# A Mamba block on images: the last token group of the first batch planned anew

## The chip, the cores and the metric

One Trainium2 chip, 8 cores, each running the same program on two of the sixteen batches. The metric is the device time of the slowest core in microseconds (us), as the median of several executions; lower is better.

## The reference

Two layers on x of shape (16, 64, 64, 256), all in float32:

```python
x = x + layer0(group_norm(x))      # a gate from a softmax over all pairs of tokens
x = x + mamba(group_norm(x))       # per column j: a sequence of 64 steps

# layer 0, per batch, n = 4096 tokens
x0, x1, x2 = xf @ w1 + b1, xf @ w2 + b2, xf @ w3 + b3
feats = einsum('bn,bnm->bm', x2, softmax(x0[:, :, None] * x1[:, None, :], axis=1))
out = sigmoid(feats) * x

# layer 1, 512 inner channels, 16 states
xc, z = split(x @ W_in.T);  xc = silu(causal_conv4(xc) + conv_b)
dt_in, B, C = split(xc @ W_xproj.T);  dt = softplus(dt_in @ W_dt.T + b_dt)
h[t] = exp(dt[t] * A) * h[t-1] + dt[t] * xc[t] * B[t]      # for each channel and state
y = sum_states(h[t] * C[t]) + xc * D_skip
out = rms_norm((y * silu(z)) @ W_out.T) * ln_w + residual
```

## The kernel before

Each core takes two batches one after the other. A batch of 4096 tokens is cut into 8 groups of 512 tokens (8 columns j of 64 steps). A batch has an opening (softmax of layer 0, then group norm; some 210 us, hardly any data from HBM) and then 8 steps, one for each group, n = 0 to 7 for the first batch and 8 to 15 for the second.

A step is 32 pairs, w = 0 to 31. A pair is one of the 16 states for two of the four blocks of 128 channels, 128 x 1024 elements. For each pair:

- SP loads one row of B and one of C from HBM, each broadcast to 128 partitions (`bcast`, 256 KB each, B three pairs ahead and C two pairs ahead);
- POOL (GpSimd) makes `drive` = u * B (L1322), at most three pairs ahead of the scans;
- ACT (ScalarE) makes the decays, two exponentials into `hbank` in PSUM (L1223), which has two places: pair w waits until pair w-2 has left its place;
- DVE (VectorE) runs the scan (L1526) and, for 22 of the 32 pairs, the product with C (L1534); for the pairs 1, 4, 7, 10, 13, 17, 20, 23, 26, 29 POOL makes that product (L1311) two pairs later, and the scan writes straight into `prod`;
- PE (TensorE) adds the products into `ybank` by transposing matmuls (`sums`, `add_states`, L856); `prod` has four places, so pair w waits for the sums of pair w-4.

Each engine has a queue of its own that it runs in order, and everything else of a step (projections of the next group, output of the previous one) is put at fixed pairs by tables of numbers: `v` counts half pairs, v = 2w or 2w+1. Nothing is reordered by a scheduler.

The last step of a batch (n = 7 and n = 15, `proj` false) has no next group to project, so it has room. It uses tables of its own: `LAST_OUT_*` (the four output tiles of the previous group: PE multiplies, ACT squares and takes the root, DVE scales and adds; all four tiles go through bank `pbank[:, 1]`, so tile i waits until DVE is done with tile i-1), `LAST_YG_ACT` (two copies out of `ybank`), `LAST_RT_ACT` (residual), `LAST_ZSILU_ACT` (`z_silu`, with two table loads around it). In step 7 only (`following` is set), each engine also does `ahead(w, b)`, the preparation of the second batch:

- SP: 16 loads of x (`load_x`, 256 KB each, two for each of 8 chunks, `LOAD_SP`), into the half of `arena` that step 6 used; later the rows (`store_rows`, `spread_rows`);
- PE: turned block q of 16 (four transposes, L588, `TURN_PE`), which needs chunk q // 2; later `GROUP_PE`, `BIAS_PE` and 8 row matmuls for the chunks (`ROWS_PE`, L612);
- ACT: the copy of the turned block with its sum (L935) and the square about a shift with its sum (L950), at `TURN_ACT`; then `moments` (L970 to L978), `deviations` (L987 to L991), `group_norm` (L1001 to L1018), `BIAS_ACT`, `ROWS_ACT` (L1044);
- DVE: extremes and offsets of the softmax at pairs 30 and 31.

A queue that waits in `ahead` holds up what stands behind it: on PE the sums of the pairs, on ACT the exponentials of the next pair.

## Time and profile before

| | us |
|---|---|
| median of 3 executions | 2205.16 (2203.57 to 2216.01) |
| the profiled execution | 2211.92 |
| its span, slowest core (7) | 2210.1 |
| its span, quickest core (4) | 2192.5 |

The profiled execution has a trace of every core; rows are of core 7, the slowest, unless another is named. The time of an execution is 1.8 us above the span of its slowest core here. A row of busy times gives for each engine the time in which it worked, which is not the time in which it was needed: what a wait costs is read from DVE's row of scans, since every pair must pass it. In a window row stand the window and its length, then busy us and count of PE matmul, PE weight load, DVE, ACT and POOL, then the granted TensorE clock (1 is 2.4 GHz, 0.5 is 1.2 GHz), the busy share of the 16 DMA engines (over 1 where packets overlap), and GB/s. A wait row gives who waited for whom, us in total, times, longest.

### The profile page before, as it was taken

The numbers are of one execution on the slowest core, as the hardware profiler recorded it, in microseconds if no ns is written. First come the engines' busy times: TensorE is split into PE (matmuls) and PEld (weight loads), VectorE is DVE, ScalarE is ACT, GpSimd is POOL, SyncE is SP. The second block draws the span as 40 slices with busy tenths as digits, with TensorE's granted clock in tenths as the row PEclk, the third lists the DMA queues.
The fourth block names the chain that finished last, engine by engine and source line by source line (L and its number), as shares of the span: only waits on it lengthen the run. The fifth ranks groups of instructions, "written<-read, shape, count | busy, mean of one in ns | idle before, by whom it ended". The sixth has DMA issues, their size and how long they took to land.

```text
span 2210.1 us, 21609 instructions; the slowest of 8 cores (2192.5 to 2210.1 us)
## 1 busy us (share of the span) xinstructions
PE 1446.6 (65%) x7092; PEld 988.2 (45%) x7092; DVE 2004.8 (91%) x1381; ACT 1481.9 (67%) x2179; POOL 1689.6 (76%) x836
## 2 busy tenths in 40 slices
PE   5000677878787878875760038787878787878655
PEld 2000345555555555554540024555555555555455
DVE  3799599999999999997889977999999999999996
ACT  3797367676767676767769926576776767676753
POOL 0000499999999999997830037999999999999995
PEclk8555898999999999897885559999999999999977
DMA  6100155454555555558640005555655666555552
GB/s 144 49 0 0 46 164 157 165 173 156 164 166 174 157 167 166 174 157 181 169 135 10 0 0 133 163 158 155 181 158 166 167 171 166 160 166 164 171 162 86
DMA packets 171161, 298.45 MB, mean 135 GB/s; under 512 B 20248, under 2 KB 38168, under 8 KB 170024
## 3 DMA queue, kind: packets, MB, share of 16 engines
q1 hardware_dynamic: 171048, 297.07, 46.4%
q8 instruction: 56, 0.92, 0.2%
q14 instruction: 57, 0.47, 0.1%
HBM read 287.46 MB, written 9.54 MB: 134 GB/s over the span
## 4 chain that ended last, share of the span: by engine, by line
DVE 34%; POOL 23%; issue 18%; ACT 10%; DMA 9%; PE 5%; SPq 1%; DVEq 0%; POOLq 0%; ACTq 0%
DVE psum L1526 18%; POOL drive L1322 14%; POOL prod L1311 7%; DVE prod L1526 6%; ACT arena L1064 6%; DVE arena L1404 6%; DMA arena<-bc_rows 4%; DMA bc_rows<-arena 2%; POOL xT L1339 2%; DVE prod L1534 2%; DMA arena<-x 1%; ACT psum L1223 1%; POOL arena L1289 1%; ACT arena L1076 1%; PE psum L612 1%
## 5 line engine op out<-in xcount | busy, mean ns | idle before, releaser
L1322 POOL TENSOR_TENSOR drive<-arena 128x1024 f32<-128x1024 f32 x512 | 1196.6, 2363 | 35.4 <-DMA arena<-bc_rows 29.0
L1223 ACT ACTIVATE psum<-arena,amat 128x512 f32<-128x512 f32 x1024 | 665.1, 682 | 431.1 <-DVE prod L1534 355.0
L1526 DVE TENSOR_TENSOR_SCAN psum<-psum,drive 128x1024 f32<-128x1024 f32 x352 | 804.0, 2284 | 51.3 <-POOL drive L1322 41.5
L856 PE MATMUL psum<-ident,prod 128*128 128x128 f32 x4096 | 580.6, 297 | 298.5 <-DVE prod L1534 292.6
L856 PEld LDWEIGHTS psum<-ident,prod 128*128 128x128 f32 x4096 | 503.0, 153 | 473.2 <-DVE prod L1534 450.0
L1534 DVE TENSOR_TENSOR prod<-psum,arena 128x1024 f32<-128x1024 f32 x352 | 430.2, 1222 | 46.0 <-PE psum L856 9.1
L1311 POOL TENSOR_TENSOR prod<-prod,arena 128x1024 f32<-128x1024 f32 x160 | 376.9, 2356 | 28.3 <-DVE prod L1526 27.6
L1526 DVE TENSOR_TENSOR_SCAN prod<-psum,drive 128x1024 f32<-128x1024 f32 x160 | 364.7, 2280 | 8.3 <-ACT psum L1223 8.1
L1339 POOL TENSOR_TENSOR xT<-xT,arena 128x512 f32<-128x512 f32 x32 | 39.3, 1268 | 376.9 <-DVE arena L1439 376.9
L1404 DVE CUSTOM_DVE_ANT_0 arena<-arena 128x4096 f32<-128x4096 f32 x64 | 280.8, 4422 | 12.9 <-ACT arena L1064 11.4
L1064 ACT ACTIVATE arena<-arena,nm,x1c 128x4096 f32<-128x4096 f32 x64 | 242.7, 3792 | 12.0 <-DVE num L1404 11.9
L643 PE MATMUL psum<-ident,gt 128*128 128x128 f32 x128 | 20.0, 327 | 294.9 <-DVE gt L1433 292.7
L750 PE MATMUL psum<-raw,cdiag 128*128 128x512 f32 x448 | 210.3, 596 | 1.5 <-ACT raw L1131 1.5
L643 PEld LDWEIGHTS psum<-ident,gt 128*128 128x128 f32 x128 | 19.0, 238 | 295.8 <-issue 152.3
L1289 POOL TENSOR_TENSOR arena<-arena 128x512 f32<-128x512 f32 x64 | 81.1, 1279 | 53.2 <-ACT arena L1148 53.2
L804 PE MATMUL psum<-wout,arena 128*128 128x256 f32 x448 | 112.2, 395 | 14.5 <-DVE osb L1482 14.0
L778 PE MATMUL psum<-win,arena 128*128 128x512 f32 x224 | 107.9, 604 | 2.5 <-DVE osb L1482 2.5
L750 PEld LDWEIGHTS psum<-raw,cdiag 128*128 128x128 f32 x448 | 77.7, 191 | 63.4 <-issue 61.4
L742 PE MATMUL psum<-arena,win 128*128 128x512 f32 x224 | 105.4, 593 | 0.0
L804 PEld LDWEIGHTS psum<-wout,arena 128*128 128x128 f32 x448 | 86.0, 198 | 38.4 <-DVE osb L1482 15.7
L849 PEld LDWEIGHTS psum<-ddiag,arena 128*128 128x128 f32 x512 | 78.0, 238 | 17.6 <-ACT arena L1206 8.0
L849 PE MATMUL psum<-ddiag,arena 128*128 128x128 f32 x512 | 81.8, 326 | 5.7 <-ACT arena L1206 3.9
(147 smaller groups left out, 1384.8 us busy)
## 6 DMA issues: line engine op xcount, KB each, us to landing
arena<-bc_rows SPq DMA_DIRECT2D x1024, 256.0 KB, 4.2
arena<-x SPq DMA_DIRECT2D x32, 256.0 KB, 10.0
arena<-x_rows SPq DMA_DIRECT2D x8, 1024.0 KB, 7.4
out<-osb SPq DMA_DIRECT2D x32, 256.0 KB, 4.1
win<-win_t SPq DMA_DIRECT2D x1, 1024.0 KB, 12.1
bc_rows<-arena SPq DMA_DIRECT2D x16, 64.0 KB, 3.8
wout<-wout_t SPq DMA_DIRECT2D x1, 512.0 KB, 4.1
wx<-wxp SPq DMA_DIRECT2D x1, 256.0 KB, 8.8
```

What stands on the lines that cost most here:

```text
L750: mm = nc.tensor.matmul(seq(pbank[:, 0, :]), cdiag[:, i, tap, :], raw[:, i, :, tap:tap + T], start=(tap == 0), stop=(tap == TAPS - 1))
L778: mm = nc.tensor.matmul(pbank[:, 1, :], g2[:, h, i * P:(i + 1) * P], win[:, h, DI:2 * DI], start=(h == 0), stop=(h == CC - 1))
L804: nc.tensor.matmul(bank[:, 0:C], yg[:, yg_slot(q, k), i * P:(i + 1) * P], wout[:, k, :], start=(k == 0), stop=(k == DK - 1))
L849: nc.tensor.matmul(ybank[:, kk, m * P:(m + 1) * P], xc_sb[:, q, k, m * P:(m + 1) * P], ddiag[:, k, :], start=(m == 0), stop=False, skip_gr ...
L856: last = nc.tensor.matmul(ybank[:, kk, m * P:(m + 1) * P], prod[:, w % SLOTS, kk, m * P:(m + 1) * P], ident[:], start=False, stop=(w % NS ...
L1064: nc.scalar.activation(ee[:, i % 2, :], x0b, ACT.Exp, bias=nm[:, 2, i:i + 1], scale=x1c[:, i:i + 1], accum_out=den[:, i:i + 1]).then_inc(s ...
L1223: nc.scalar.activation(hbank[:, w % 2, kk, :], dt_sb[:, q, k, :], ACT.Exp, scale=amat[:, k, s:s + 1]).then_inc(s_da, 1)
L1311: nc.gpsimd.tensor_tensor(pair, pair, c_sb[:, w % 4:w % 4 + 1, :].to_broadcast([P, 2, GT]), ALU.mult).then_inc(s_pp, 1)
L1322: nc.gpsimd.tensor_tensor(drive[:, (n * PAIRS + w) % DRIVES, :, :], u_sb[:, q, 2 * half:2 * half + 2, :], b_sb[:, w % 4:w % 4 + 1, :].to_b ...
L1404: nc.vector.tensor_tensor_reduce(out=ee[:, i % 2, :], in0=ee[:, i % 2, :], in1=x2b, scale=1.0, scalar=0.0, op0=ALU.mult, op1=ALU.add, accu ...
L1526: nc.vector.tensor_tensor_scan(wide(state), wide(decay), wide(drive[:, (n * PAIRS + w) % DRIVES, :, :]), 0.0, ALU.mult, ALU.add).then_inc( ...
L1534: nc.vector.tensor_tensor(prod[:, w % SLOTS, :, :], decay, c_sb[:, w % 4:w % 4 + 1, :].to_broadcast([P, 2, GT]), ALU.mult).then_inc(s_pr, 1)
```

## The change

The tables of step 7 (and, by `LAST_*`, of step 15) get other numbers, and three waits are adapted. The first load of x no longer waits for the last scan of step 6 but for its last exponential, the fifth gets a wait for step 6's last drive; turned block 1 waits for output tile 0, which now comes before it; output tile 1 instead of tile 0 waits for all turned blocks. No instruction is added or taken away.

```diff
-LOAD_SP = (1, 1, 2, 2, 3, 4, 5, 5, 6, 7, 8, 8, 9, 10, 11, 11)
-TURN_PE = (2, 2, 3, 4, 4, 5, 6, 6, 7, 8, 8, 9, 10, 10, 11, 12)
-TURN_ACT = (4, 4, 5, 6, 6, 7, 8, 8, 9, 10, 10, 11, 12, 12, 13, 14)
-
-LAST_RT_ACT = (21, 2)
-LAST_OUT_PE = (30, 38, 43, 50)
-LAST_OUT_ACT = (35, 43, 50, 57)
-LAST_OUT_DVE = (18, 21, 25, 30)
-
-MOMENTS_ACT = 15
-GROUP_PE = (15, 16)
-GROUP_ACT = (17, 18)
-LAST_ZSILU_ACT = 12
-LAST_YG_ACT = (37, 37, 3, 3)
-BIAS_PE = 18
-BIAS_ACT = 20
-ROWS_PE = (19, 20, 21, 22, 24, 25, 26, 27)
-ROWS_ACT = (25, 29)
-ROWS_SP = (25, 29)
-SPREAD_SP = (26, 30)
+LOAD_SP = tuple(range(16))
+TURN_PE = (5, 6, 7, 8, 9, 10, 10, 11, 12, 13, 14, 14, 16, 17, 18, 19)
+TURN_ACT = (6, 7, 8, 9, 9, 10, 11, 12, 12, 13, 15, 15, 18, 18, 19, 19)
+
+LAST_RT_ACT = (2, 20)
+LAST_OUT_PE = (6, 40, 46, 52)
+LAST_OUT_ACT = (8, 42, 48, 54)
+LAST_OUT_DVE = (5, 21, 24, 27)
+
+MOMENTS_ACT = 20
+GROUP_PE = (21, 21)
+GROUP_ACT = (21, 22)
+LAST_ZSILU_ACT = 6
+LAST_YG_ACT = (35, 35, 3, 3)
+BIAS_PE = 23
+BIAS_ACT = 23
+ROWS_PE = (23, 24, 24, 25, 26, 27, 27, 28)
+ROWS_ACT = (26, 29)
+ROWS_SP = (26, 29)
+SPREAD_SP = (27, 30)
...
                             if i == 0:
-                                sp.wait_ge(s_h, n * PAIRS + H_CREDIT)
+                                sp.wait_ge(s_da, n * UNITS)
+                            elif i == 4:
+                                sp.wait_ge(s_db, n * PAIRS + DRIVE_CREDIT)
                             elif i == 8:
...
                         pe.wait_ge(s_dt, n * DK)
                         pe.wait_ge(s_zd, n * DK)
+                        if q == 1:
+                            pe.wait_ge(s_od, (n - 2) * GTILES + (1 + OUT_CREDIT))
...
-                    if i == 0 and following is not None:
+                    if i == 1 and following is not None:
                         pe.wait_ge(s_xtd, following * (NG * CC) + NG * CC)
```

SP's queue at the start of step 7, before (L491 stores an output, L435 is a row of B or C, L503 a load of x):

```order
L491 DMA out<-osb 64x4x256 x2
L435 DMA arena<-bc_rows 128x512 x4
L503 DMA arena<-x 64x4x256 x2
L435 DMA arena<-bc_rows 128x512 x2
L503 DMA arena<-x 64x4x256 x2
L435 DMA arena<-bc_rows 128x512 x2
L503 DMA arena<-x 64x4x256
L435 DMA arena<-bc_rows 128x512 x2
```

and now (L505 is the load of x), a pattern that goes on for 16 pairs:

```order
L493 DMA out<-osb 64x4x256 x2
L435 DMA arena<-bc_rows 128x512 x2
L505 DMA arena<-x 64x4x256
L435 DMA arena<-bc_rows 128x512 x2
L505 DMA arena<-x 64x4x256
```

The sixteen loads stood in 11 pairs, five times two in one; now one stands in each of 16.

ACT's queue in the pairs 3 to 8 of step 7, before (L1176 is `z_silu`, L922 its table load, L935 and L950 a turned block):

```order
L1223 ACTIVATE psum<-arena,amat 128x512 x6
L935 ACTIVATE xT,sums<-psum 128x512 x2
L944 ACTIVATE shift<-sums 128x1
L950 ACTIVATE arena,sums<-xT,shift 128x512
L1223 ACTIVATE psum<-arena,amat 128x512 x2
...
L1176 ACTIVATE arena<-arena 128x2048
L922 ACT_TABLE_LOAD
L935 ACTIVATE xT,sums<-psum 128x512
```

and now (four lines are added to each line number: L1180 is `z_silu`, L939 and L954 a turned block, L1186 output tile 0):

```order
L1227 ACTIVATE psum<-arena,amat 128x512 x4
L1180 ACT_TABLE_LOAD
L1180 ACTIVATE arena<-arena 128x2048
L926 ACT_TABLE_LOAD
L1227 ACTIVATE psum<-arena,amat 128x512 x2
L1186 ACTIVATE sqj,ssq<-psum 128x256
...
L1227 ACTIVATE psum<-arena,amat 128x512 x4
L939 ACTIVATE xT,sums<-psum 128x512
```

`z_silu` stood in pair 6, in front of two turned blocks; it now stands in pair 3, and the first turned block in pair 6.

PE's queue in the pairs 18 to 27 of step 7, before (L600 is the bias, L612 a chunk's row matmul, L804 half an output tile, L856 the sums):

```order
L600 MATMUL psum<-gn,w3r 12x1 x2
L804 MATMUL psum<-wout,arena 128x256 x4
L808 MATMUL psum<-ident,arena 128x128 x2
L612 MATMUL psum<-xT,w3s 12x512 x2
L856 MATMUL psum<-ident,prod 128x128 x16
L612 MATMUL psum<-xT,w3s 12x512 x2
L856 MATMUL psum<-ident,prod 128x128 x8
L804 MATMUL psum<-wout,arena 128x256 x2
```

and now, from pair 23 on:

```order
L604 MATMUL psum<-gn,w3r 12x1 x2
L616 MATMUL psum<-xT,w3s 12x512 x2
L860 MATMUL psum<-ident,prod 128x128 x8
L616 MATMUL psum<-xT,w3s 12x512 x6
L860 MATMUL psum<-ident,prod 128x128 x16
L808 MATMUL psum<-wout,arena 128x256 x4
L812 MATMUL psum<-ident,arena 128x128 x2
L616 MATMUL psum<-xT,w3s 12x512 x2
L860 MATMUL psum<-ident,prod 128x128 x8
L616 MATMUL psum<-xT,w3s 12x512 x6
```

The eight row matmuls stood in the pairs 19 to 27, mostly one at a time between sums; they now stand in 23 to 28, three of them in a row twice.

## Rows read from the trace of the kernel before

**Rows 1.** Span of the slowest core, with its granted TensorE clock.

```profile
core 7: 2210.1 us, clock 0.857
```

**Rows 2.** Windows, core 7: steps 6 and 7, cut at pair 17, and step 15 from there.

```profile
901.90:959.30 57.40, 48.75 (x244) 33.09 (x243) 56.30 (x39) 36.55 (x63) 57.07 (x28) 0.94 0.58 183
959.30:1006.40 47.10, 36.67 (x182) 24.38 (x180) 45.89 (x28) 36.49 (x54) 45.54 (x23) 0.93 0.50 147
1006.90:1083.30 76.40, 43.02 (x244) 38.70 (x242) 55.05 (x33) 53.26 (x131) 58.63 (x28) 0.75 0.92 193
1083.30:1137.20 53.90, 43.16 (x204) 26.98 (x205) 48.30 (x38) 26.12 (x60) 39.55 (x17) 0.88 0.57 185
2140.30:2191.20 50.90, 32.48 (x168) 28.53 (x167) 47.73 (x34) 21.81 (x42) 41.72 (x18) 0.73 0.41 125
```

**Rows 3.** Windows, core 0: step 7, the same cut.

```profile
1004.20:1071.80 67.60, 43.44 (x244) 39.59 (x242) 55.02 (x34) 53.12 (x131) 58.45 (x28) 0.75 0.94 215
1071.80:1124.70 52.90, 42.95 (x203) 27.00 (x204) 48.03 (x36) 26.11 (x60) 39.90 (x18) 0.88 0.58 176
```

**Rows 4.** Waits, 1006.9 to 1083.3: us in total, times, longest.

```profile
PE psum L588 <- DMA arena<-x: 26.6, 8, 6.8
POOL drive L1322 <- DMA arena<-bc_rows: 15.7, 8, 3.4
...
DVE psum L1526 <- ACT psum L1223: 8.2, 4, 4.4
DVE prod L1526 <- ACT psum L1223: 7.4, 3, 3.3
```

**Rows 5.** Windows inside the loads of x: core 7, then core 0.

```profile
1022.00:1056.00 34.00, 19.90 (x104) 18.26 (x105) 19.49 (x11) 26.58 (x59) 22.99 (x12) 0.70 1.08 200
...
1020.00:1054.00 34.00, 21.21 (x115) 19.65 (x116) 24.34 (x14) 28.23 (x62) 28.20 (x14) 0.70 1.09 227
```

**Rows 6.** Loads of x in step 7, issue to landing; the page's issues.

```profile
DMA to landing us min/median/max: 9.6/13.3/17.3
...
arena<-bc_rows SPq DMA_DIRECT2D x1024, 256.0 KB, 4.2
```

**Rows 7.** Timeline of ACT: start, us, line, what. Pairs 5 to 7.

```profile
1032.28 1.28 ACT L1176 ACT_TABLE_LOAD   x1
...
1036.80 0.60 ACT L935 ACTIVATE xT<-psum 128x512 f32<-128x512 f32 x1
...
1038.09 0.58 ACT L935 ACTIVATE xT<-psum 128x512 f32<-128x512 f32 x1
```

**Rows 8.** Timeline of ACT: `moments`, `group_norm`, each with its neighbour.

```profile
1073.54 0.19 ACT L970 ACTIVATE gt<-sums 128x8 f32<-128x8 f32 x1
...
1075.94 1.29 ACT L1223 ACTIVATE psum<-arena,amat 128x512 f32<-128x512 f32 x2
...
1085.62 0.41 ACT L1001 ACTIVATE lnv<-psum,gs 128x1 f32<-128x1 f32 x2
...
1088.95 2.51 ACT L1223 ACTIVATE psum<-arena,amat 128x512 f32<-128x512 f32 x4
```

**Rows 9.** PE by form, 1083.3 to 1137.2: busy, mean ns.

```profile
L856 PE MATMUL psum<-ident,prod 128*128 128x128 f32 x116 | 16.5, 302 | 0.0
L612 PE MATMUL psum<-xT,w3s 128*12 128x512 f32 x32 | 15.1, 594 | 0.0
L804 PE MATMUL psum<-wout,arena 128*128 128x256 f32 x24 | 7.8, 473 | 4.3 <-DVE osb L1482 4.3
```

**Rows 10.** Timeline of PE: three sums at either clock.

```profile
1067.84 2.78 PE L856 MATMUL psum<-ident,prod 128*128 128x128 f32 x24
...
1076.42 4.44 PE L856 MATMUL psum<-ident,prod 128*128 128x128 f32 x24
```

**Rows 11.** Waits in step 7 from pair 17 on.

```profile
DVE prod L1534 <- PE psum L856: 3.4, 1, 3.4
```

**Rows 12.** Timeline of DVE, step 15, pair 27.

```profile
2176.62 1.23 DVE L1534 TENSOR_TENSOR prod<-psum,arena 128x1024 f32<-128x1024 f32 x1 [2.48 <-PE psum L856]
```

## The prediction

> **What bounds the kernel now.** I first look at the spans: core 7 is the slowest [rows 1], and an execution takes 1.8 us more than its span (2211.92 against 2210.1). Then I compare windows of steps that do the same work. Step 6 needs 57.4 us from the scan of pair 0 to that of pair 17 and 47.1 us from there to its last product [rows 2]; DVE is busy for 56.3 and 45.9 us of these, POOL for 57.1 and 45.5 us. So an ordinary step is bound by DVE, with POOL hardly a microsecond behind, and nothing is to be had there. Step 7 runs the same pairs without a projection, yet needs 76.4 and 53.9 us [rows 2], on the quicker core 0 67.6 and 52.9 us [rows 3]. These are 10 to 19 us lost in the first part and some 6 to 7 in the second. The reader should see in the same rows that DVE's busy time hardly differs: all of it is waiting.
>
> The waits of the first part name the releasers [rows 4]: PE waits 26.6 us for loads of x in 8 waits, POOL 15.7 us for rows of B and C, and DVE 8.2 + 7.4 us for exponentials of ACT, which itself stands behind turned blocks that PE delivers late. Behind all of them is the DMA: in the middle of the loads its engines are busy at a share of 1.08 and 1.09 and move 200 GB/s on core 7 and 227 on core 0 [rows 5]. A load of x takes 13.3 us to land (9.6 to 17.3), while a row takes 4.2 us in the run of the kernel [rows 6]. That is a full queue, and I take those two rates as its capacity with loads of x in the mix.
>
> **Loads of x and turned blocks.** The last load of chunk c stood at most one pair ahead of its turned block, for five chunks in the same pair; now it stands 4, 4, 4, 3, 3, 3, 3 and 3 pairs ahead. A pair takes 57.4 / 17 = 3.4 us, so the lead grows from 0 to 3 us to 10 to 14 us. Against a landing of 9.6 to 17.3 us that takes away most of PE's 26.6 us; what remains is a few us on core 7, which PE can give, since DVE asks for sums only four pairs later.
>
> But the bytes stay. Until pair 17 the queue has to bring 17 pairs of two rows and 16 loads, 50 transfers of 256 KB or 13.1 MB. At 227 GB/s that takes 57.7 us, at 200 GB/s 65.5 us. This is the floor for the first part, where scan work alone would need 57.4 less some 1.3 us, as two of the three output tiles go elsewhere (a tile is scaled and added by DVE in about 0.5 us more a pair). Core 0 then is at 57.7 instead of 67.6 us, core 7 at 65.5 instead of 76.4: 9.9 and 10.9 us. Rows now queue evenly behind one load instead of two, but they still queue, and POOL has no slack to absorb it, so I give back 1 us: **10 us gained**. The bounds: if the DMA stays as late as it is, no gain at all; if its capacity grows as the mix thins, 76.4 - 56.1 = 20 us on core 7 and 11.5 on core 0.
>
> The Trainium skill ("DMA: Bandwidth & Descriptors", section Bandwidth) gives each core about half of its HBM domain when both stream, some 358 GB/s. By that, 13.1 MB would be an estimated 37 us and no floor at all, and the first part would come out at scan speed. The trace disagrees: 200 to 227 GB/s with the engines full [rows 5].
>
> **z_silu and the earlier output tile.** `z_silu` with its two table loads takes 1036.80 - 1032.28 = 4.5 us [rows 7], a turned block with its square 1.29 us [rows 7], and in pair 6 they stood together: 7.1 us in front of the exponentials of pair 7, part of DVE's 15.6 us for ACT. In pair 3 nothing else stands by it. ACT has until the scan of pair 4, about 7.1 us after its exponentials of pair 3, for 1.29 + 4.5 + 1.29 = 7.1 us: at worst 0.1 us late. Output tile 0 in pairs 3 to 5 is the place where steps with a projection have it, and costs the same there as in pair 18. The added wait of turned block 1 for it holds PE until DVE's end of pair 5; the sums behind it come about 1.5 us later, with four places of products between. Zero, and if that cover were gone 1.5 us once.
>
> **Moments, group norm and bias, pairs 18 to 23.** These were spread over pairs 12 to 20 and now stand behind four turned blocks. From its exponentials of pair 18 through pair 22, ACT has 5 x 1.29 = 6.5 us of exponentials, 4 copies and 5 squares (1.29 a pair of them, so 5.9), `moments` 2.4 and `group_norm` 3.3 [rows 8], output tile 1 and `deviations` together 1.8: 19.9 us. DVE does those five pairs in 2 x 2.2 + 3 x 3.6 + 0.5 = 15.7 to 16.9 us. ACT can be two pairs ahead, which hides part. Followed pair by pair, the scans of 20 and 21 come 1.1 and 1.5 us late. The pairs 17 to 20 had a delay of about 1 us for the same group norm before, so the net cost is 1.6 us. From above it is bounded by the whole excess, 4 us, from below by -1, the old delay gone.
>
> **Row matmuls, pairs 23 to 28.** PE has there 8 chunks (15.1 us for eight [rows 9]), two output tiles (7.8 / 3 plus the residual's transposes, 2.4 each at full clock) and the sums of 7 pairs (0.93 each, 2.78 / 3 [rows 10]): 15.1 + 4.8 + 6.5 = 26.4 us against 19.5 us of DVE. Four places of products hide about 7. What shows is ACT: its copy of the second four chunks in pair 29 waits for the last chunk from pair 28, and the exponentials of pair 30 stand behind it, some 2.2 us late; output tile 3 adds 0.9. PE also stands idle in pair 21, waiting for ACT's deviations. Before, right behind the wait for the same statistics, three sums took 4.44 instead of 2.78 us [rows 10], a ratio that speaks for the lower of its two clock levels (1.2 GHz) for most of it; that adds up to 2 us. On the other side the 3.4 us that DVE waited for sums at pair 27 [rows 11] go: there tile 3 waited on PE for tile 2 in the same pair, now it has two pairs between; and the late spread of rows around pair 30 goes, some 1 to 2 us. Together with the part above I get 54 to 55 us for the second part instead of 53.9 and 52.9: **1 us lost**, between -5 (48.5 us, all waits gone) and +7.
>
> **Step 15.** It uses the same tables for its output tiles. DVE waits 2.48 us for sums there, in pair 27 [rows 12], for the same reason as in step 7, and nothing is put in its place, since `ahead` does not run. Its second part takes 50.9 us [rows 2] with four tiles, and step 6's 47.1 with one. The wait goes: **2.5 us gained**. The opening of the second batch starts when DVE's last product and offsets are through, and moves with them; it hides nothing of the gain.
>
> **Sum.** 10 - 1 + 2.5 = 11.5 us. The profiled execution would come to 2211.9 - 11.5 = 2200.4, the median of the runs shown, 2205.2, to 2193.7. I predict **2194 us**.
>
> **Rivals.** (1) *The queue stays the bound*: bytes do not shrink and each late row goes straight to POOL. For it: the share of 1.08 lasts through the first part (0.92 over all of it [rows 2]), and the new demand, 3 x 256 KB in 3.4 us, is 231 GB/s, above both rates. Against it: the old plan asked for the same bytes in fewer pairs. The first part gains half, 5 us: 2199. (2) *All waits go*: with fewer loads in the mix the capacity rises and the second part's estimates are too dark. First part 13, second part 3, step 15 2.5: 18.5 us, 2187. (3) *Slower*: PE falls behind for good in pairs 23 to 28. If the idle time of pair 21 leaves it at the lower clock level, the 26.4 us become 26.4 x 4.44 / 2.78 = 42 us against 19.5 us of scans; with 7 hidden, 15.7 us of stall and the opening later by it, in place of the 3 I counted. Then 2194 + 13 = 2207, slower than before. It decides from a PE load of about 38 us on, where the stall eats the gain. Against it: in the second part before, the mean clock was 0.88 [rows 2] with waits of 3 us in it. (4) *The change does nothing*: if DVE's first part were bound by ACT alone, the moved loads would only swap waits; then only step 15 gains, 2203.
>
> **Chances.** Forecast 0.55, covering 2190 to 2198; rival 1 0.16, rival 2 0.16, rival 3 0.08, rival 4 0.05. A difference under 1% (22 us) can hardly be told from none by a measurement of this kernel, and every case but the far ends of rivals 2 and 3 lies within it. The range, 2184 to 2205, leaves out rival 3 and a part of rival 2. Faster by over 1% (below 2183.1): 0.06; within 1%: 0.93; slower: 0.01.
>
> **What would show it.** In the profile after: the first part of step 7 at 57 to 60 us on quick cores and about 65 on a core of 200 GB/s; PE's waits for x under 8 us; DMA share near 1 in that whole part and not only up to pair 14; ACT late for the scans of pairs 20 and 21; the second part at 52 to 56 us with the wait in pair 27 replaced by one around 30; step 15 shorter by 2.5 us. The prediction is wrong if PE's clock stays near 0.5 from pair 21 on, or if POOL's waits for rows grow beyond 15.7 us.

## The result, and the profile after

| | before | after |
|---|---|---|
| median of 20 runs, us | 2207.89 | 2201.40 |
| lowest and highest, us | 2202.01 to 2227.46 | 2193.86 to 2208.38 |
| the profiled execution's own time, us | 2211.92 | 2193.86 |
| mean span of its eight cores, us | 2200.2 | 2187.5 |

The ratio of after to before is 0.9968 with an interval of 0.9953 to 0.9984: about 7.1 us gained, between 3.5 and 10.4. I had forecast 11.5. The direction was right and 2201.4 lies in the range of 2184 to 2205, but the size was too large by more than the interval allows.

The two profiled executions differ by 18 us, far more than the medians. That of before lay 4 us above its median and that of after is the lowest of its 20 runs. A single pair of profiles overstates this change, so below I read stretches of step 7 and step 15 rather than spans, and as means over the eight cores where a number carries an argument. In the profile of before the cores 0 to 3, and in that of e7 the cores 4 to 7, were granted a lower clock over the whole execution than the other four (0.83 against 0.86, 0.79 against 0.86); of before all eight are used, since its second part of step 7 takes 51.7 us on either four, of e7 the cores 0 to 3 alone.

The spans by core of after:

```profile
core 0: 2179.1 us, clock 0.866
...
core 2: 2192.1 us, clock 0.867
...
core 7: 2191.1 us, clock 0.862
```

The windows of core 7 that answer to [rows 2] and [rows 5]: step 7 to the scan of pair 17, from there to its last product, inside the loads, and step 15 from pair 17. The columns are as there: window, length, busy time (and instructions) of PE, PE's weight loads, DVE, ACT and POOL, the granted clock, the DMA share and GB/s.

```profile
1006.70:1068.60 61.90, 38.21 (x234) 34.17 (x232) 55.62 (x35) 45.43 (x95) 55.25 (x27) 0.83 1.03 223
1068.60:1124.20 55.60, 44.39 (x217) 29.96 (x216) 47.91 (x34) 34.06 (x97) 43.00 (x19) 0.86 0.68 184
...
1022.00:1056.00 34.00, 19.45 (x115) 17.89 (x114) 29.39 (x18) 25.82 (x62) 31.66 (x17) 0.80 1.07 230
...
2124.10:2172.30 48.20, 30.39 (x166) 27.08 (x165) 47.24 (x32) 21.05 (x41) 41.64 (x18) 0.76 0.44 133
```

The first part fell from 76.4 to 61.9 us on core 7. Inside the loads DVE is now busy for 29.39 of 34 us, where it was 19.49 before [rows 5]; the DMA engines are as full as before (1.07), but move 230 GB/s instead of 200. That is core 7, which was the slowest of before's eight: in the same window, 1022 to 1056 us, the eight cores moved 200 to 243 GB/s before, 229 in the mean, and 208 to 230 after, 221 in the mean. So the queue does not move more in a microsecond than it did. What changed on every core is how long it is full: the share over the whole first part is 0.92 in the mean before and 1.05 after. Step 15 from pair 17 on fell from 50.9 to 48.2 us. The second part of step 7 rose from 53.9 to 55.6.

Core 0, the quick one of [rows 3], in its first part:

```profile
999.90:1059.80 59.90, 37.49 (x234) 34.31 (x234) 55.23 (x35) 45.38 (x95) 55.58 (x27) 0.82 1.04 231
```

The waits of core 7 in the first part answer to [rows 4] (us in total, times, longest):

```profile
POOL drive L1326 <- DMA arena<-bc_rows: 6.4, 7, 2.6
...
PE psum L592 <- DVE osb L1486: 5.7, 1, 5.7
...
PE psum L592 <- DMA arena<-x: 3.9, 2, 2.8
...
DVE psum L1530 <- POOL drive L1326: 2.5, 3, 1.5
...
DVE psum L1530 <- ACT psum L1227: 2.3, 2, 1.6
```

PE's wait for loads fell from 26.6 to 3.9 us, POOL's for rows from 15.7 to 6.4, and DVE's for exponentials from 15.6 to 2.3. PE waits 5.7 us once for DVE's output tile 0, the wait that the change adds, and DVE shows no wait for PE in this part. The landing of a load of x, which was 9.6, 13.3 and 17.3 us [rows 6], is now:

```profile
DMA to landing us min/median/max: 7.3/10.0/11.9
```

In the second part of step 7, core 7:

```profile
POOL drive L1326 <- DMA arena<-bc_rows: 6.7, 3, 5.3
...
ACT raw L1048 <- PE psum L616: 5.6, 2, 3.9
...
DVE psum L1530 <- ACT psum L1227: 4.7, 3, 2.3
...
ACT b3s L1042 <- PE psum L604: 3.1, 1, 3.1
...
PE psum L663 <- ACT gs L995: 2.4, 1, 2.4
```

DVE's wait of 3.4 us for sums at pair 27 [rows 11] is gone. Its own timeline shows what it waits for now; these are the scans of pairs 20, 21, 24 and 30, and the first reduction of the extremes, each with its wait in brackets:

```profile
1078.64 2.29 DVE L1530 TENSOR_TENSOR_SCAN prod<-psum,drive 128x1024 f32<-128x1024 f32 x1 [0.61 <-ACT psum L1227]
...
1082.27 2.30 DVE L1530 TENSOR_TENSOR_SCAN psum<-psum,drive 128x1024 f32<-128x1024 f32 x1 [1.34 <-ACT psum L1227]
...
1094.44 2.30 DVE L1530 TENSOR_TENSOR_SCAN psum<-psum,drive 128x1024 f32<-128x1024 f32 x1 [2.28 <-ACT psum L1227]
...
1115.16 2.30 DVE L1530 TENSOR_TENSOR_SCAN psum<-psum,drive 128x1024 f32<-128x1024 f32 x1 [1.05 <-ACT psum L1227]
...
1120.30 0.27 DVE L1389 TENSOR_REDUCE ext<-x01t 32x1 f32<-32x128 f32 x1 [1.48 <-DMA x01t<-x_rows]
```

In step 15, the place of [rows 12], the scan and product of pair 27 now stand without a wait (between them DVE scales output tile 3):

```profile
2155.30 2.27 DVE L1530 TENSOR_TENSOR_SCAN psum<-psum,drive 128x1024 f32<-128x1024 f32 x1
...
2157.86 1.21 DVE L1538 TENSOR_TENSOR prod<-psum,arena 128x1024 f32<-128x1024 f32 x1
```

The stretches as means over eight cores (of e7 over cores 0 to 3), of every kernel profiled here (us). "First" is scan 0 to scan 17 of step 7, "second" from there to the end of its last scan, split at pairs 23 and 28. The next two columns are PE's waits for x and POOL's for rows in the first part; the last is step 15 from scan 17.

| kernel | first | second (17-23, 23-28, 28-31) | PE, x | POOL, rows | step 15 |
|---|---|---|---|---|---|
| before | 69.4 | 51.7 (20.3, 18.5, 12.9) | 20.4 | 8.9 | 49.1 |
| after | 61.6 | 53.3 (21.2, 17.5, 14.6) | 5.3 | 6.3 | 46.7 |
| e11: after again | 61.5 | 53.9 (21.2, 17.8, 14.9) | 5.9 | 5.8 | 46.7 |
| e1: loads as before | 65.6 | 55.0 (21.2, 17.9, 15.9) | 0.0 | 9.1 | 46.7 |
| e2: after, half of x | 57.8 | 54.4 (21.2, 18.1, 15.0) | 0.0 | 0.9 | 46.7 |
| e3: before, half of x | 62.2 | 51.2 (20.3, 18.1, 12.8) | 4.5 | 0.8 | 48.8 |
| e4: before, late tiles | 68.7 | 51.6 (21.2, 17.9, 12.5) | 18.6 | 7.4 | 47.1 |
| e5: z_silu late | 62.8 | 54.1 (21.3, 17.9, 14.9) | 6.3 | 7.1 | 46.7 |
| e6: all one earlier | 64.0 | 56.7 (20.8, 22.4, 13.4) | 11.8 | 6.7 | 47.0 |
| e7: row chain earlier | 61.4 | 54.9 (21.2, 17.9, 15.8) | 4.7 | 4.7 | 46.7 |
| e8: PE filled | 62.5 | 52.4 (21.3, 16.2, 14.9) | 5.6 | 7.1 | 46.7 |
| e9: half the row matmuls | 61.5 | 53.4 (21.3, 18.2, 13.9) | 5.2 | 5.6 | 46.7 |
| e10: fill and split | 61.2 | 51.5 (21.3, 16.2, 14.0) | 5.2 | 5.5 | 46.7 |

After against before: -7.8, +1.6 and -2.4 us, 8.6 gained in all. One piece of work crosses the cuts: output tile 0 moved from pair 18 to pair 5. Step 15 up to scan 17 grew by it from 56.7 to 57.0 us, so this step gains 2.1 us as a whole, and in step 7 a like 0.3 us stands in the first part instead of the second. The sum is then 8.3. The mean span fell by 12.7; the other 4 us lie ahead of step 7 and between the steps, where the two kernels do the same, and where the start of step 7 in the profiles of all these kernels spreads from 1002.9 to 1008.0 us. I take them for scatter, and the timed runs (7.1) agree with the 8.3.

The first part differs much between the cores of one profile: 65.5 to 76.4 us before, 58.1 to 64.5 after. Its means repeat better than that (69.4 and, in e4, where it is unchanged, 68.7; 61.6 and 61.5), but I read no difference of under 1 us from them.

### The profile page after: what moved, and what is told of

It reads as the page before. It is cut to its first block, busy times and chain, and to the rows that moved or that the text cites. A ratio compares the mean times of both kernels' runs of the same rounds, so it can differ in the third digit from the quotient of the medians.

```text
span 2192.1 us, 21609 instructions; the slowest of 8 cores (2179.1 to 2192.1 us)
## 1 busy us (share of the span) xinstructions
PE 1436.5 (66%) x7092; PEld 979.2 (45%) x7092; DVE 2004.3 (91%) x1381; ACT 1482.3 (68%) x2179; POOL 1689.3 (77%) x836
## 4 chain that ended last, share of the span: by engine, by line
DVE 38%; POOL 21%; issue 20%; ACT 10%; DMA 5%; PE 5%; SPq 1%; DVEq 0%; POOLq 0%; ACTq 0%
DVE psum L1530 21%; POOL drive L1326 12%; DVE prod L1530 7%; ACT arena L1068 6%; POOL prod L1315 6%; DVE arena L1408 6%; DMA arena<-bc_rows 2%; DVE prod L1538 2%; POOL xT L1343 2%; DMA bc_rows<-arena 1%; PE psum L616 1%; POOL arena L1293 1%; ACT psum L1227 1%; DVE arena L1497 1%; ACT arena L1080 1%
## 5 line engine op out<-in xcount | busy, mean ns | idle before, releaser
L1408 DVE CUSTOM_DVE_ANT_0 arena<-arena 128x4096 f32<-128x4096 f32 x64 | 280.8, 4422 | 14.5 <-ACT arena L1068 13.0
L647 PE MATMUL psum<-ident,gt 128*128 128x128 f32 x128 | 20.3, 331 | 295.8 <-DVE gt L1437 293.9
L754 PEld LDWEIGHTS psum<-raw,cdiag 128*128 128x128 f32 x448 | 77.2, 190 | 62.8 <-issue 60.9
L808 PEld LDWEIGHTS psum<-wout,arena 128*128 128x128 f32 x448 | 84.3, 194 | 20.8 <-issue 11.5
```

What stands on the lines that cost most here:

```text
L754: mm = nc.tensor.matmul(seq(pbank[:, 0, :]), cdiag[:, i, tap, :], raw[:, i, :, tap:tap + T], start=(tap == 0), stop=(tap == TAPS - 1))
L808: nc.tensor.matmul(bank[:, 0:C], yg[:, yg_slot(q, k), i * P:(i + 1) * P], wout[:, k, :], start=(k == 0), stop=(k == DK - 1))
L1408: nc.vector.tensor_tensor_reduce(out=ee[:, i % 2, :], in0=ee[:, i % 2, :], in1=x2b, scale=1.0, scalar=0.0, op0=ALU.mult, op1=ALU.add, accu ...
```

## The experiments

Three theories stood at the outset: the lead of the loads over their turned blocks made the gain; the rate at which loads and rows share the DMA queue made it; or it came from what moved on ACT. For the second part: ACT, PE, PE's clock, or the DMA queue.

**e1, the loads back at their old pairs**, everything else as after:

```diff
-LOAD_SP = tuple(range(16))
+LOAD_SP = (1, 1, 2, 2, 3, 4, 5, 5, 6, 7, 8, 8, 9, 10, 11, 11)
```

> The kernel after with the sixteen loads of x at their old pairs (11 pairs, five times two in one); turned blocks and all else stay late. Mean over the cores of step 7's first part (scan 0 to scan 17): 69.4 us before, 61.6 after. Theory 'lead' (turned blocks waited for x, nothing else counts): the leads only grow, so it stays at 61 to 62 us and PE's waits for x fall from 5.3 to under 1 us. Rival 'rate' (too many bytes at a time make the rows of B and C late for POOL): 64 to 67 us, POOL's waits for rows go from 6.3 to 9 us or more, and about half of the gain of the first part is lost.

Median 2202.48 us against 2205.83 of before, ratio 0.9987 [0.9973, 1.0]. PE no longer waits for x at all, and yet the first part is 65.6 us, 4.0 more than after: POOL's waits for rows go back from 6.3 to 9.1 us. The loss lies in the pairs 4 to 12, which take 34.8 us before, 31.3 in e1 and 27.4 in after (25.7 in step 6). There the loads of x come up to two in a pair, and the rows behind them are held up, with the queue as full as in after. The windows of core 7, the first part and the stretch inside the loads:

```profile
1007.40:1071.70 64.30, 38.30 (x234) 35.03 (x233) 55.73 (x35) 45.37 (x95) 56.20 (x28) 0.81 0.97 227
1022.00:1056.00 34.00, 18.52 (x114) 17.59 (x112) 28.08 (x18) 24.19 (x58) 29.77 (x15) 0.80 1.06 232
```

So of the 7.8 us some 4 come from spreading the loads, one a pair over 16 pairs instead of 11. The other 3.8 come from what e1 keeps of the change, the later turned blocks above all. That PE still waits 5.3 us for x in after costs nothing that shows: e1 takes these waits away and gains nothing by it.

**e2 and e3, half of the bytes of x in step 7**, on after and on before. The same edit in both; after's lines:

```diff
-                sp.dma_start(xin[64 * jj:64 * jj + 64, c, :, :],
-                             of_batch(x, b)[:, GJ * c + jj:GJ * (c + 1):2, :]).then_inc(s_xl[c], 16)
+                m = 2 if b else GTILES
+                sp.dma_start(xin[64 * jj:64 * jj + 64, c, 0:m, :],
+                             of_batch(x, b)[:, GJ * c + jj:GJ * c + jj + 2 * m - 1:2, :]).then_inc(s_xl[c], 16)
...
-                                                   xin[:, c, m, h * P:(h + 1) * P], ident[:])
+                                                   xin[:, c, m % 2 if b else m, h * P:(h + 1) * P], ident[:])
```

> The kernel after, but for the second batch each load of x brings only half of its block (128 KB instead of 256), and the transposes read that half twice: the same instructions everywhere, 2.1 MB fewer until pair 17 of step 7. Its output for the second batch is not the reference's. Theory 'queue' (13.1 MB against some 230 GB/s are the floor of the first part): 61.6 falls to 57 or 58 us, POOL's waits for rows fall from 6.3 to under 3 us. Rival 'engines' (ACT and PE with their turned blocks set the rest): 60.5 to 61.6 us.

> The kernel before with the same half loads of x for the second batch, transposes reading the half twice. Its output for the second batch is not the reference's. Theory 'queue': the first part of step 7 falls from 69.4 to 59 to 61 us, PE's waits for x from 20 to under 6 us. Rival 'engines' (turned blocks and z_silu crowd ACT in pairs 4 to 8): it stays at 64 us or more, since ACT has the same work in the same pairs.

e2: 2195.94 us, ratio to before 0.9967 [0.9935, 0.9998]. e3: 2197.29 us, 0.9959 [0.9945, 0.9974]. With half the bytes after's first part is 57.8 us, which is the pace of an ordinary step (57.4 [rows 2]), and POOL's waits for rows are nearly gone (0.9 us). Before's is 62.2, between what its two theories expected (59 to 61, and 64 or more). The first part of e2 on core 7:

```profile
1008.70:1066.30 57.60, 36.09 (x233) 32.66 (x232) 55.21 (x36) 45.14 (x95) 56.38 (x28) 0.85 0.83 217
```

The four values make a square. The bytes were worth 69.4 - 62.2 = 7.2 us before and are worth 61.6 - 57.8 = 3.8 in after: 3.4 us of the gain is the queue. The other 4.4 is 62.2 - 57.8, what the old places of turned blocks and `z_silu` cost before even with the light queue. That is e1's split by another way, within the scatter of 1 us. The DMA queue still bounds after's first part, by 3.8 us.

**e4, the output tiles alone**, on before:

```diff
-LAST_OUT_PE = (30, 38, 43, 50)
-LAST_OUT_ACT = (35, 43, 50, 57)
-LAST_OUT_DVE = (18, 21, 25, 30)
+LAST_OUT_PE = (30, 40, 46, 52)
+LAST_OUT_ACT = (35, 42, 48, 54)
+LAST_OUT_DVE = (18, 21, 24, 27)
```

> The kernel before, with only the output tiles 1 to 3 of the last steps moved to the pairs that the kernel after gives them (PE 20, 23, 26, DVE 21, 24, 27); tile 0 stays at PE 15, DVE 18. Theory 'tile behind tile' (the wait of 2.5 us in pair 27 comes from tile 3 on PE waiting for tile 2 on DVE in the same pair): step 15's second part falls by 2 to 2.5 us from 49.1 us, step 7's second part by up to 3 from 51.7, the whole time by 3 to 5 us. Rival 'PE load' (PE is merely full there, and the tiles take the same time wherever they stand): step 15 falls by under 1 us and in step 7 the wait moves to another pair.

2210.17 us against 2210.04, ratio 1.0 [0.9978, 1.0022]. Step 15 from pair 17 is 47.1 us, nearly all of after's gain (49.1 to 46.7), so the wait of a tile behind a tile is its cause. In step 7 I had expected up to 3 us, and the tiles alone bring nothing: 51.6 for 51.7 us. The wait at pair 27 goes there too, but 0.9 us in the mean goes into pairs 17 to 23, most of it on cores 2 and 5, where DVE waits 2.9 and 1.9 us for output tile 1. Two us in one step are too little for the timed runs to show.

**e5, z_silu with its two table loads in its old place** (in pair 6, among the turned blocks):

```diff
-LAST_ZSILU_ACT = 6
+LAST_ZSILU_ACT = 12
```

> The kernel after with z_silu back in pair 6 (4.5 us of ACT, beside the first turned block). Theory 'crowded ACT': 4.5 + 1.3 us stand in front of the exponentials of pair 7, DVE waits 1.5 to 3 us for them, and the first part goes from 61.6 to 63 to 64.5 us. Rival: ACT is far enough ahead now, the first part stays within 0.5 us of 61.6.

2201.04 us, ratio 0.996 [0.9925, 0.9995]. The first part rises from 61.6 to 62.8 us, but one core makes most of it: core 1 takes 69.8 us, with 14.1 us of POOL's waits for rows, and the other seven take 61.8 in the mean. The place of `z_silu` is worth 1 us at the most, and may be worth nothing.

**e6, group norm, bias and row matmuls one pair earlier, and the turned blocks from the fifth on up to two**, on after:

```diff
-TURN_PE = (5, 6, 7, 8, 9, 10, 10, 11, 12, 13, 14, 14, 16, 17, 18, 19)
-TURN_ACT = (6, 7, 8, 9, 9, 10, 11, 12, 12, 13, 15, 15, 18, 18, 19, 19)
+TURN_PE = (5, 6, 7, 8, 8, 9, 10, 10, 11, 12, 13, 13, 15, 15, 17, 17)
+TURN_ACT = (6, 7, 8, 9, 9, 10, 11, 12, 12, 13, 14, 15, 16, 16, 18, 18)
...
-MOMENTS_ACT = 20
-GROUP_PE = (21, 21)
-GROUP_ACT = (21, 22)
+MOMENTS_ACT = 19
+GROUP_PE = (20, 20)
+GROUP_ACT = (20, 21)
...
-BIAS_PE = 23
-BIAS_ACT = 23
-ROWS_PE = (23, 24, 24, 25, 26, 27, 27, 28)
+BIAS_PE = 22
+BIAS_ACT = 22
+ROWS_PE = (22, 23, 24, 24, 25, 25, 26, 27)
```

Output tile 1, the rows' copies, stores and spreads move a pair earlier with them.

> The kernel after with the turned blocks from the fourth on up to two pairs earlier (the last on PE in 17, ACT in 18, at most two in an ACT pair), and everything behind them (moments, deviations, group norm, bias, row matmuls, copies, stores, spreads) one pair earlier; output tile 1 too. Theory 'crowded ACT, then late rows': the waits of the scans of 20, 21 and 24 (0.6 + 1.4 + 2.2 us) shrink to under 2.5 together, and the wait at pair 30 for the second rows (2.5 us with ACT's) goes; second part of step 7 from 53.3 to 50 or 51 us. The lead over the loads is one pair less, PE waits for x 8 to 12 us instead of 5.3, the first part stays within 1 us of 61.6. Whole time 2 to 3 us under the kernel after. Rival 'the lead was needed': the first part grows by 2 us or more and eats it.

2204.03 us against 2210.04, ratio 0.9974 [0.9947, 1.0]. The waits of the scans 20, 21 and 24 go, as expected, and the end is better, 13.4 us from pair 28 instead of 14.6. The rest is worse, against an expected second part of 50 or 51 us. With less lead PE waits 11.8 us for x and the first part is 64.0. And pairs 23 to 28 take 22.4 us instead of 17.5. On core 4, PE's timeline shows the bias matmuls and two chunks of the row matmuls:

```profile
1077.38 0.26 PE L604 MATMUL psum<-gn,w3r 128*12 128x1 f32 x4 [3.23 <-ACT w3s L1022]
...
1078.74 3.59 PE L616 MATMUL psum<-xT,w3s 128*12 128x512 f32 x4 [1.11 <-ACT b3s L1042]
...
1087.16 1.89 PE L616 MATMUL psum<-xT,w3s 128*12 128x512 f32 x4
```

and the windows of the same core over the wait and behind it:

```profile
1074.00:1078.70 4.70, 0.40 (x6) 0.17 (x4) 3.84 (x4) 4.49 (x18) 4.70 (x3) 0.53 0.33 124
1078.70:1085.00 6.30, 6.26 (x19) 3.14 (x20) 6.17 (x4) 2.60 (x4) 4.64 (x3) 0.54 0.62 170
1085.00:1090.00 5.00, 5.00 (x25) 2.89 (x23) 3.24 (x4) 2.17 (x6) 5.00 (x3) 1.00 0.31 77
```

PE was busy for 0.40 of 4.70 us, and in the next 6.30 us, with PE busy for 6.26 of them, the granted clock is 0.54, so for nearly all of it the lower level of 1.2 GHz. A chunk of row matmuls costs 3.59 us instead of 1.89, and the 16 sums behind it take 3.03. Then the clock is back at 1.00. This is the beginning of my third rival's mechanism, not the whole: the lower level costs PE some 2.8 us here, and DVE's waits in pairs 23 to 28 on this core come to 6.4 us, for ACT's roots of two output tiles and for exponentials. How much of the 4.9 us is the clock's was not separated.

**e7, the end of the row chain one pair earlier alone**:

```diff
-ROWS_PE = (23, 24, 24, 25, 26, 27, 27, 28)
-ROWS_ACT = (26, 29)
-ROWS_SP = (26, 29)
-SPREAD_SP = (27, 30)
+ROWS_PE = (23, 24, 24, 25, 26, 26, 27, 27)
+ROWS_ACT = (26, 28)
+ROWS_SP = (26, 28)
+SPREAD_SP = (27, 29)
```

> The kernel after with only the end of the row chain one pair earlier: row matmuls 5, 6 and 7 in pairs 26, 27, 27 instead of 27, 27, 28, ACT's second copy, the store and the spread in 28, 28, 29 instead of 29, 29, 30. Theory 'late rows': pairs 28 to 31 of step 7, 14.6 us against 11.6 in an ordinary step, fall to 12.5 to 13.5. Rival 'PE full': the row matmuls delay the sums more, ACT's copy in 28 stands in front of the exponentials of 29 as it did of those of 30, and the stretch stays at 14 us or more.

2198.05 us, ratio 0.995 [0.9923, 0.9977], not separable from after's. From pair 28 on its cores 0 to 3 take 15.3 to 16.4 us, no better than the 14.0 to 14.7 that these cores take in after's profile, so 'late rows' is refuted. The scan of 30 no longer waits for ACT, but the scan of 29 waits instead, now that eight chunks stand in one pair less, on three of the four cores for PE's sums. Core 0:

```profile
1108.18 2.29 DVE L1530 TENSOR_TENSOR_SCAN prod<-psum,drive 128x1024 f32<-128x1024 f32 x1 [3.25 <-PE psum L860]
```

**e8, PE kept busy across its two short waits** at pair 21, by small matmuls that add a product with a column of zeros into the bank of the sums, and so leave it as it is:

```diff
                     group_means(b, 0)
+                    if b:
+                        fill(6)
                 if w == GROUP_PE[1]:
                     group_deviations(b, 0)
+                    if b:
+                        fill(5)
...
+            def fill(count):
+                for _ in range(count):
+                    nc.tensor.matmul(ybank[:, 0, 0:P], w3s[:, 0, 0:1].to_broadcast([P, P]), ident[:],
+                                     start=False, stop=False, skip_group_check=True)
```

> The kernel after with 11 matmuls of 128 x 128 more in PE's pair 21 of step 7: six behind the group means, five behind the group deviations, each adding a product with a zero column into the sums (nothing changes in the output). They stand where PE waits 2.4 us for ACT and 1.8 us for the product of pair 21, and should take about 0.27 us each. Theory 'clock' (PE's clock falls in these waits, and the two sums and the output tile behind them take 3.7 and 2.8 us instead of 2.0 and 2.0): both come down to the short times, the wait of the scan of 24 (1.1 to 2.3 us) falls to under 1 us, pairs 23 to 28 from 17.5 to 16.0 to 16.8 us, the second part from 53.3 to 51 to 52.5. Rival 'no clock, only work': the fill delays the sums by up to 1 us and the second part stays at 53.3 or grows.

2199.05 us against 2207.96, ratio 0.9959 [0.9941, 0.9978]. First PE in after, core 7, behind its waits at pair 21, then the same place in e8, core 1:

```profile
1083.98 0.38 PE L663 MATMUL psum<-dev,gavg 128*128 128x2 f32 x2 [2.43 <-ACT gs L995]
...
1086.12 3.67 PE L860 MATMUL psum<-ident,prod 128*128 128x128 f32 x16 [1.76 <-DVE prod L1538]
...
1089.59 2.79 PE L808 MATMUL psum<-wout,arena 128*128 128x256 f32 x8
```

```profile
1085.86 0.38 PE L673 MATMUL psum<-dev,gavg 128*128 128x2 f32 x2 [1.00 <-ACT gs L1005]
...
1086.10 1.36 PE L631 MATMUL psum<-ident,w3s 128*128 128x128 f32 x10
...
1087.99 1.97 PE L870 MATMUL psum<-ident,prod 128*128 128x128 f32 x16 [0.53 <-DVE prod L1548]
...
1089.79 1.89 PE L818 MATMUL psum<-wout,arena 128*128 128x256 f32 x8
```

The same 16 sums take 1.97 instead of 3.67 us and the same output tile 1.89 instead of 2.79. The granted clock over the 16 sums is 0.50 in after and 1.00 in e8. Pairs 23 to 28 take 16.0 us on seven of eight cores, where after has 16.0 to 18.5, and on these seven the wait of scan 24 is gone. The one core of after that needs 16.0 us confirms it without any fill. On core 2 the first wait was short:

```profile
1085.09 0.38 PE L663 MATMUL psum<-dev,gavg 128*128 128x2 f32 x2 [0.93 <-ACT gs L995]
...
1087.16 1.97 PE L860 MATMUL psum<-ident,prod 128*128 128x128 f32 x16 [1.68 <-DVE prod L1538]
```

So it is shown that in after, too, PE goes to the lower clock behind two waits of 2.4 and 1.8 us, and that this costs 1.3 us in pairs 23 to 28 (1.6 against e11). The whole second part gains less, 0.9 us, since the end from pair 28 on is no shorter. The fill does not always help: on core 5 of e8 the 16 sums still took 3.33 us at a clock of 0.56.

**e9, half the row matmuls**, to see whether PE's load is what holds the second part:

```diff
-                    for h in range(CC):
+                    halves_of = 1 if b else CC
+                    for h in range(halves_of):
...
```

> The kernel after, but for the second batch each chunk's row matmul is done for one half of the channels only (0.95 instead of 1.89 us, 7.6 us less of PE in the pairs 23 to 28 of step 7). Its output for the second batch is not the reference's. Theory 'PE load makes the rows late': the waits at 24 and 30 go nearly whole, pairs 23 to 31 from 32.1 to 29 us, the second part from 53.3 to 50 or 50.5. Rival 'ACT and the DMA make the rows late' (group norm before, stores and spreads behind): under 1 us of it goes.

2201.12 us, ratio 0.9976 [0.9955, 0.9998]. The second part is 53.4 us, as in after (53.3 and, in e11, 53.9). The wait of scan 30 for ACT goes, 1.05 us in after. That of scan 24 stays (2.1 us in the mean, 1.4 and 1.7 in after and e11), and the extremes still wait for their rows, 1.65 us in the mean of the cores (up to 3.04), where after has 1.38. SP's timeline on core 2 shows why: first the spread of the first rows, then the store of the second rows and their loading by tile:

```profile
1104.08 0.90 SPq L521 DMA_DIRECT2D arena<-x_rows  x2
...
1110.61 0.84 SPq L511 DMA_DIRECT2D x_rows<-raw  x1
...
1117.35 0.79 SPq L518 DMA_DIRECT2D x01t<-x_rows  x2
```

The store is issued at 1110.61, and the load that waits for its completion at 1117.35, 6.7 us later, though it carries three rows of 8 KB. Ahead of it in the queue stand the two broadcasts of the first spread, each 1 MB, and three rows. The store of the first rows, with no broadcast ahead, takes 2.4 us on the same core (issued at 1100.83, the load at 1103.19). So when PE and ACT are relieved, the end of step 7 is held by a small store behind a large transfer.

**e10, e8's fill and the first spread split**: only x0's broadcast goes out at pair 27, x2's follows behind the second rows.

```diff
+                broadcast(f, 0, s_x02[f])
+                if f or not b:
+                    broadcast(f, 1, s_x2)
+                if f and b:
+                    broadcast(0, 1, s_x2)
...
-                    act.wait_ge(s_x02[f], b * 32 + 32)
+                    act.wait_ge(s_x02[f], b * 16 + 16)
...
+                dve.wait_ge(s_x2, b * 32 + 32)
```

`broadcast(f, i, done)` is the one DMA that stood in the loop over `i` before.

> The kernel of the last fill experiment, and of the 2 MB that the first spread puts on the DMA queue in pair 27, the second MB (x2, which only DVE's first reduction of the softmax needs) goes to the end, behind the second spread in pair 30; the waits follow. Theory 'queue before the second rows' (the store of the second rows stands 3 to 7 us behind 2 MB of the first spread, so pair 30 waits 1.5 to 2.6 us for its extremes): the wait falls to under 0.7 us, pairs 28 to 31 from 14.6 to 13 or 13.5 us, the second part from 52.4 to 51, and the opening stays at its length, since x2 lands about 3 us later but is asked for 4 us later than x0. Rival 'round trip' (store, its landing, the load take that long anyway): the stretch stays at 14.5 us or more. Second rival: the opening starts later by 1 to 3 us for x2 and takes the gain back.

2191.34 us (2187.4 to 2209.5) against 2209.31 of before, ratio 0.9918 [0.9887, 0.995]; e11, after unchanged and measured beside it, 2199.37, ratio 0.9958 [0.9933, 0.9983]. So it beats both kernels: some 18 us less than before and 8 less than after (eight of its ten runs lie below the lowest of e11's twelve). Of the 8 us the stretches show 5: 2.7 in step 7 and 2.2 in the opening behind it, against e11. SP on core 7:

```profile
1101.57 0.42 SPq L529 DMA_DIRECT2D arena<-x_rows  x1
...
1110.34 0.84 SPq L512 DMA_DIRECT2D x_rows<-raw  x1
...
1112.70 0.79 SPq L519 DMA_DIRECT2D x01t<-x_rows  x2
...
1113.54 1.35 SPq L529 DMA_DIRECT2D arena<-x_rows  x3
```

From the store's issue to the load behind it are 2.4 us. SP of after on the same core, where both broadcasts stand ahead:

```profile
1105.21 0.89 SPq L521 DMA_DIRECT2D arena<-x_rows  x2
...
1113.97 0.84 SPq L511 DMA_DIRECT2D x_rows<-raw  x1
...
1118.21 0.79 SPq L518 DMA_DIRECT2D x01t<-x_rows  x2
```

The store is issued 8.8 us behind the spread in either kernel; with 2 MB ahead of it, it takes 4.2 us, with 1 MB 2.4. Core 7 is one of the worse cores of after: the eight take 2.3 to 4.5 us, 3.3 in the mean, and e10's eight all take 2.3 or 2.4, as the first rows' store does with no broadcast ahead. The extremes' wait falls from 1.4 to 0.9 us, where I had expected under 0.7 (so much is left to the rival 'round trip'), and the second part is 51.5. The larger piece is one I had not looked at: the softmax of the second batch needs x0 spread. These are ACT's first two instructions of it, in after and in e10, core 7:

```profile
1127.58 0.23 ACT L1057 ACTIVATE nm<-nm 128x32 f32<-128x32 f32 x1 [11.23 <-DMA arena<-x_rows]
...
1127.84 3.80 ACT L1068 ACTIVATE arena<-arena,nm,x1c 128x4096 f32<-128x4096 f32 x1
```

```profile
1122.33 0.23 ACT L1075 ACTIVATE nm<-nm 128x32 f32<-128x32 f32 x1 [9.61 <-DVE nm L1419]
...
1122.60 3.80 ACT L1086 ACTIVATE arena<-arena,nm,x1c 128x4096 f32<-128x4096 f32 x1
```

In after it waits for the spread, in e10 for DVE's offsets. Measured from the end of the last scan the first exponential begins 2.6 us later in e10 on every core, in after 4.5 in the mean (3.8 to 5.4) and in e11 3.9. Everything up to the next step starts by that earlier: from the end of the last scan of step 7 to the first scan of step 8 it is 207.7 us in e10, 210.5 in after and 209.9 in e11. My expectation had the opening unchanged.

**e11, after unchanged, again**:

> The kernel after, unchanged, beside the one above on the same chip: its ratio to the kernel before should come again at 0.995 to 0.998, step 7's first part within 1 us of 61.6 and the second within 1 us of 53.3. Both theories of the remaining losses expect the same here; it shows how far one profiled execution differs from another.

Its stretches repeat those of after's first profile within 0.6 us, and its ratio of 0.9958 lies in the expected 0.995 to 0.998.

## Why the prediction came out as it did

**The first part: the mechanism right, sized 10 us, measured 7.8.** PE's waits for x fell below my 8 us (3.9 on core 7, 5.3 in the mean), the DMA share is 1.03 in the whole part, the quick core 0 is at 59.9 us against 57 to 60. But the gain is a mean over cores, and I had worked out two. Core 0 and core 7 gained 7.7 and 14.5 us; before had 69.4 in the mean, where my 67.6 and 76.4 [rows 2, 3] were one of the quicker cores and the worst of a single execution. This is why the forecast of 11.5 us is too large by more than the interval allows, though 2201.4 us lies in its range.

**The floor by bytes: the step that failed.** I took 200 GB/s as core 7's capacity and set its floor at 65.5 us. It took 61.9. The 200 GB/s belonged to that core in that execution: its first part moved 223 GB/s in after and 227 in e1, and the seven other cores of before moved 222 to 243 in the window in which it moved 200. So it was no property of the core. The bytes were a little short too: the window moved 61.90 us x 223 GB/s = 13.8 MB where I had 13.1, as 37 rows were issued in it and not 34. That core 0 comes out near my 57.7 us proves nothing about a floor, since a window's bytes over its rate give its own length. What shows that bytes bind is that the queue is full over the whole first part on every core (shares of 1.03 to 1.06), and that half of x brings it to scan speed (e2).

The Trainium skill ("DMA: Bandwidth & Descriptors", section Bandwidth) states some 358 GB/s a core when both cores of a domain stream. By that rate the bytes would not bind, and halving x would change nothing; it gave 3.8 us. In the loads of x the engines are busy at a share of 1.05 and more and move 200 to 243 GB/s. But in after, core 7 moves 340 GB/s at a share of 0.93 from 1109.0 to 1113.9 us, when the two broadcasts of the first spread fill the queue. These go in pieces of 8 KB, rows of B and C in pieces of 2 KB and loads of x in pieces of 1 KB. So what a full queue moves depends on the transfers in it; that the size of the pieces makes the difference is likely by this, and was not tested.

**z_silu, the output tile 0, the added wait: right at zero.** PE waits 5.7 us for tile 0, four places of products cover it as I had counted, and no wait of DVE for PE follows. e2 has `z_silu`, tile 0 and the added wait where after has them, and with the light queue its pairs 4 to 12 take 25.2 us, no more than step 6's 25.7. e5 prices the place of `z_silu` at 1.2 us with one bad core and 0.2 without it, so I can't tell it from nothing.

**The shares in the gain.** My prediction gave the whole 10 us to the lead. The runs give about half of it to the lead and the later turned blocks (3.8 by e1, 4.4 by e2 and e3) and half to the even rate of loads (4.0 and 3.4), of which I had expected no help: "they still queue".

**Pairs 17 to 23: right, somewhat dark.** I had the scans of 20 and 21 late by 1.1 and 1.5 us; they are late by 0.61 and 1.34. The stretch costs 0.9 us net (20.3 to 21.2) where I had 1.6, and some 0.3 us of that difference is output tile 0, which is no longer in it.

**Pairs 23 to 31: the sum right, its parts partly not.** I had +1 for the whole second part, measured +1.6. PE's clock behind its idle time in pair 21 was right: up to 2 us estimated, 1.3 shown by e8. The 3.4 us wait at pair 27 went as said. The wait around pair 30 came, but of 1.05 us for ACT instead of 2.2, and pair 24 lost 2.28 on core 7 (1.4 in the mean) that I had not placed: ACT's bias waits 3.1 us for PE, which stands at the lower clock, and the exponentials of 24 stand behind it. The other miss: I booked the late spread of rows as a gain of 1 to 2 us ("go"). It turned into a new wait of 1.4 us for the second rows (0.04 before). Part of it is their store behind the first spread's 2 MB, as e9 and e10 show; with that removed, 0.9 us of it is left. I had looked at PE and ACT there and not at the DMA queue.

**Step 15: right, a little large.** 2.5 us forecast and 2.4 measured from scan 17 on; over the whole step it is 2.1, and e4 gets 2.0 of it with the tiles alone.

**Rivals.** The first, that the queue stays the bound, is as near the truth as my forecast: its first part of 5 us lies below the 7.8 measured as my 10 lies above, and its whole gain, 6.5 us by its own terms, lies inside the measured 3.5 to 10.4, where my 11.5 does not. The second did not come. The third did not come in after, whose mean clock from pair 23 to 28 is 0.95 to 1.00. Its beginning is real: e6 puts PE at the lower level for one chunk and most of 16 sums, but on core 4 the clock is back at 1.00 from 1085.0 us on. The fourth is refuted by the first part.

**The opening.** I wrote that it starts when DVE is through and "moves with them". In after it waits for the spread of x0 instead: after's softmax begins 4.5 us after the last scan (3.9 in e11) and before's 4.3, so it did not cost the change anything, but it hid 1.3 to 1.9 us that were to be had.

## What to carry to other kernels

Where two streams share a full DMA queue, place the less urgent transfers at an even rate and give their consumers more lead; both halves counted here, and waits that remain on an engine with slack need no cure. Take a queue's rate from several cores and executions before you build a floor on it. Look in the queue at what stands ahead of a small transfer whose completion somebody waits for, and send large broadcasts by parts in the order in which they are needed. Two short waits of PE close together can set its clock back for what follows: when moving a chain that PE waits for, look at the granted clock behind the wait, since a pair either way decides.

## What the runs showed of the hardware

- A full queue does not have one rate. In the same 34 us of step 7 of one execution, with the engines' share at 1.06 to 1.09, the eight cores moved 200 to 243 GB/s. The core that moved 200 moved 230 in the same window of after, and the median landing of its 256 KB loads fell from 13.3 to 10.0 us. Two loads in a pair are not the reason by themselves: e1 has them, and moves 232 GB/s there at a share of 1.06. What held this core back in the execution of before stays open.
- A queue filled with 1 MB broadcasts in pieces of 8 KB moved 340 GB/s at a share of 0.93 (after, core 7, 1109.0 to 1113.9 us), against the 200 to 243 of rows and loads in pieces of 2 and 1 KB.
- TensorE fell to its lower level behind waits of 2.4 and 1.8 us with short work between them, and stayed there for the next sums and, on three cores, the output tile (3.67 and 2.79 us on core 7 instead of 1.97 and 1.89). Behind waits of 0.9 and 1.7 us, on core 2 of the same execution, it did not fall. The Trainium skill ("TensorE: Matmul & The Clock Gate", section What's actually happening) says that the clock falls when the array idles, and by that filling the waits should give it back; it did, 1.3 us, on seven of eight cores.
- A store of three rows of 8 KB took 2.3 to 4.5 us to complete behind 2 MB of broadcasts issued 8.8 us ahead of it on seven cores of after and 6.4 us ahead on the eighth, and up to 5.4 us in e11. It took 6.7 us on core 2 of e9, when they were issued 6.5 us ahead, and 2.3 or 2.4 us on all cores of e10, behind 1 MB issued 8.8 us ahead. The last is what the first rows' store takes with no broadcast ahead (2.3 or 2.4 us on seven cores of after).
